# x loaded token by token and transposed by SyncE's transfers, in an attention and FFN layer on eight cores

## The chip, the cores and the metric

One Trainium2 chip, all 8 cores. Each core runs the same program on one of the 8 sequences of the batch; the cores exchange nothing. The time is device microseconds of the slowest core. In the names below TensorE is PE, VectorE is DVE, ScalarE is ACT, GpSimd is POOL and SyncE is SP; PEld is TensorE's weight load. POOL and SP issue the transfers, which 16 DMA engines carry out.

## The reference

For each sequence, x is [2048 tokens, 1024 channels] in f32, with 16 heads of 64:

```
qkv  = x @ w_qkv.T                        # q, k, v: [2048, 16, 64] each
attn = softmax(causal(q @ k.T * 64**-0.5))  # clipped, +1e-6 and +1e-8 in the normalisation
x    = layernorm(x + (attn @ v) @ w_proj.T)
P    = x @ U1                             # [2048, 256]
H    = gelu(P @ V1 + b1)                  # [2048, 4096]
x    = layernorm(x + (H @ U2) @ V2 + b2)
```

## The kernel before

There is no scheduler: each engine's program is written out by hand in the functions `pe`, `dve`, `act`, `pool` and `sp`, runs in that order, and waits on semaphores.

The first stage makes q, k and v. `x_bf` holds x channel-major in bf16: partition p of chunk cc (0 to 7) is channel 128 cc + p, and its row has all 2048 tokens. The host hands x over transposed (`xT`), so that POOL's eight loads at L707 bring one chunk each, 1 MB in f32, cast to 512 KB of bf16 on the way. Between them POOL issues the eight chunks of the q and k weights (`wqk_bf`, L709), and behind them four loads of the v weights (`wv_bf`, L712). Each chunk raises a semaphore of its own, `s_lx[cc]` or `s_lw[cc]`.

TensorE then goes through 16 slices `sl` of 128 output channels each, the q slice and the k slice of each pair of heads in turn. A slice is four quarters of 512 tokens (`hf`, `n4`), a quarter is eight matmuls over the chunks cc (L262), accumulated in PSUM. In slice 0 each matmul waits for its two chunks. ScalarE evicts half a slice at a time (L599) into `q_pairs` or `k_pairs` (`qp0` to `qp7`, `kp0` to `kp7`, 128 x 2048 bf16). From the second slice on, pieces of q k.T of finished pairs (L238, L243) are put between the quarters, and VectorE takes the row maxima from them (L507, L510). Then come 16 tiles of v, and after them the attention proper, head by head, the output projection, the layernorms and the FFN.

SP loads two small tables of biases, and then waits until ScalarE has the first tile of row maxima (`mt_sb`, L748), which it copies into `q_stage`; later it loads `x_f32` from `xT` for the residual, and stores the output. POOL copies q and k of each head into `q_stage` and `k_stage` (`qs`, L722, and `ks`, L724), and the tiles of the output projection's weights into `wp_ot` (`wpot`, L716 and L739).

Of the kernel before, what the change touches and what calls it, by code (L numbers as in the profile page):

```python
# [7 lines left out]
F32 = mybir.dt.float32  # L8
# [5 lines left out]
T = 2048  # L14
D = 1024
# [3 lines left out]
NCC = D // 128  # L19
NTT = T // 128  # L20
# [13 lines left out]
def strip_jobs(p2):  # L34

    out = []
    for i in range(NTT):
        out += [(p2, i, cb) for cb in range(i // 4 + 1)]
        if i >= 4:
            out.append((p2, i, None))  # L40
    return out
# [15 lines left out]
def build_nc():  # L57
    nc = bass.Bass("TRN2", target_bir_lowering=False)
    i_x = nc.dram_tensor("xT", [D, T], F32, kind="ExternalInput").ap()
    i_wqk = nc.dram_tensor("wqkT", [D, 2 * D], F32, kind="ExternalInput").ap()  # L60
    i_wv = nc.dram_tensor("wvT", [D, D], F32, kind="ExternalInput").ap()
    i_wp = nc.dram_tensor("wpT", [D, D], F32, kind="ExternalInput").ap()
# [10 lines left out]
    def alloc(st, name, shape, dt, side="left"):  # L73
        return st.enter_context(nc.sbuf_tensor(name, shape, dt, side=side))

    def sem(name):
        return stack.enter_context(nc.semaphore(name))
# [17 lines left out]
    q_pairs = [alloc(grpQKV, f"qp{i}", [128, T], BF16, side="right") for i in range(8)]  # L95
    k_pairs = [alloc(grpQKV, f"kp{i}", [128, T], BF16, side="right") for i in range(8)]
# [5 lines left out]
    x_bf = alloc(grpB, "x_bf", [128, NCC * T], BF16, side="right")  # L102
# [34 lines left out]
    Q_bf = [alloc(grpE, f"Q_bf{i}", [128, 1024], BF16, side="right") for i in range(2)]  # L137

    wv3 = i_wv.rearrange("(c p) o -> p c o", p=128)
    wp3 = i_wp.rearrange("(c p) o -> p c o", p=128)  # L140
    u13 = i_u1.rearrange("(c p) r -> p c r", p=128)
    u23 = i_u2.rearrange("(f p) r -> p f r", p=128)
# [5 lines left out]
    s_msk = sem("s_msk")  # L148
    s_cst = sem("s_cst")
    s_lx = [sem(f"s_lx{i}") for i in range(NCC)]  # L150
    s_lw = [sem(f"s_lw{i}") for i in range(NCC)]
    s_lv = [sem(f"s_lv{i}") for i in range(4)]
    s_grp = sem("s_grp")
# [52 lines left out]
    n = 1  # L206
# [9 lines left out]
    def pe(e):  # L216
# [32 lines left out]
        for sl in range(16):  # L249
            pair, is_q = sl // 2, sl % 2 == 0  # L250
            woff = 128 * pair + (0 if is_q else 1024)
            for hf in range(2):
                PS = PSX[hf]
                if sl > 0:
                    e.wait_ge(s_ev, 2 * (sl - 1) + hf + 1)
                for n4 in (0, 1):
                    nn = 2 * hf + n4
                    for cc in range(NCC):
                        if sl == 0:
                            e.wait_ge(s_lx[cc], 16)  # L260
                            e.wait_ge(s_lw[cc], 16)
                        mm = e.matmul(PS[:, 512 * n4:512 * n4 + 512],  # L262
                                      wqk_bf[:, cc * 2048 + woff:cc * 2048 + woff + 128],
                                      x_bf[:, cc * T + 512 * nn:cc * T + 512 * nn + 512],
                                      start=(cc == 0), stop=(cc == NCC - 1))
                    if n4 == 1:
                        mm.then_inc(s_grp, 1)
                    pump(3)
            if not is_q:
                strips.extend(strip_jobs(pair))  # L270
# [125 lines left out]
        for ot in range(NCC):  # L396
            e.wait_ge(s_wp[ot % 2], 16 * (ot // 2 + 1))
            for th in range(2):
# [4 lines left out]
                for n2 in range(2):  # L403
                    for cc in range(NCC):
                        c = 1024 * th + 512 * n2
# [13 lines left out]
        for tb in range(2):  # L419
# [3 lines left out]
            for cc in range(NCC):  # L423
                if tb == 0:
                    e.wait_ge(s_xh, cc + 1)
                for rt in range(2):
                    for hf in range(2):
                        c = 1024 * rt + 512 * hf
# [6 lines left out]
            for ft in range(33):  # L435
# [13 lines left out]
                if ft > 0:  # L449
                    f = ft - 1  # L450
                    e.wait_ge(s_hb, 32 * tb + f + 1)
                    for rt in range(2):
                        for hf in range(2):
                            c = 1024 * rt + 512 * hf
# [6 lines left out]
            for ot in range(NCC):  # L461
# [3 lines left out]
                for rt in range(2):  # L465
                    for hf in range(2):
                        c = 1024 * rt + 128 * ot
# [230 lines left out]
    def pool(e):  # L698
        for n, (t, op, fill, pattern, mul) in enumerate((
                (I_bf, ALU.not_equal, 1.0, -1, 1), (I_f32, ALU.not_equal, 1.0, -1, 1),  # L700
                (M_TU, ALU.is_ge, MASKVAL, 1, -1), (M_TL, ALU.is_ge, MASKVAL, -1, 1))):
            e.memset(t[:, :], 0.0).then_inc(s_pz, 1)
            e.wait_ge(s_pz, n + 1)
            e.affine_select(out=t[:, :], in_=t[:, :], compare_op=op, fill=fill, base=0,
                            pattern=[[pattern, 128]], channel_multiplier=mul).then_inc(s_msk, 1)
        for cc in range(NCC):
            e.dma_start(out=x_bf[:, cc * T:cc * T + T],  # L707
                        in_=i_x[128 * cc:128 * cc + 128, :]).then_inc(s_lx[cc], 16)
            e.dma_start(out=wqk_bf[:, cc * 2048:cc * 2048 + 2048],  # L709
                        in_=i_wqk[128 * cc:128 * cc + 128, :]).then_inc(s_lw[cc], 16)  # L710
        for i in range(4):
            e.dma_start(out=wv_bf[:, i * 2048:i * 2048 + 2048].rearrange("p (c o) -> p c o", c=2),  # L712
                        in_=wv3[:, 2 * i:2 * i + 2, :]).then_inc(s_lv[i], 16)
        e.wait_ge(s_vt8, 1)
        for ot in range(2):
            e.dma_start(out=wp_ot[ot][:, :].rearrange("p (c o) -> p c o", c=8),  # L716
                        in_=wp3[:, :, 128 * ot:128 * ot + 128]).then_inc(s_wp[ot], 16)
        for h in range(H):
            pair, prow = h // 2, 64 * (h % 2)
            if h >= 2:  # L720
                e.wait_ge(s_stg, NGRP * (h - 1))
            e.dma_start(out=q_stage[h % 4][0:64, :],  # L722
                        in_=q_pairs[pair][prow:prow + 64, :]).then_inc(s_sq[h % 2], 16)
            e.dma_start(out=k_stage[h % 2][0:64, :],  # L724
                        in_=k_pairs[pair][prow:prow + 64, :]).then_inc(s_sk[h % 2], 16)
        e.wait_ge(s_mul, 64)
        for dst, off, ap, c in (
                (U1_bf, 0, u13[:, :, :], 8), (V1_bf[0], 0, i_v1[0:128, 0:2048], 0),
                (V1_bf[0], 2048, i_v1[0:128, 2048:4096], 0), (V1_bf[1], 0, i_v1[128:256, 0:2048], 0),
                (V1_bf[1], 2048, i_v1[128:256, 2048:4096], 0), (U2_bf, 0, u23[:, 0:8, :], 8),  # L730
                (U2_bf, 2048, u23[:, 8:16, :], 8), (U2_bf, 4096, u23[:, 16:24, :], 8),
                (U2_bf, 6144, u23[:, 24:32, :], 8), (V2_bf, 0, v23[:, :, :], 2)):
            d = dst[:, off:off + 2048]
            if c:
                d = d.rearrange("p (c o) -> p c o", c=c)
            e.dma_start(out=d, in_=ap).then_inc(s_fw, 16)
        for ot in range(2, NCC):
            e.wait_ge(s_pj, 2 * (ot - 1))
            e.dma_start(out=wp_ot[ot % 2][:, :].rearrange("p (c o) -> p c o", c=8),  # L739
                        in_=wp3[:, :, 128 * ot:128 * ot + 128]).then_inc(s_wp[ot % 2], 16)  # L740

    def sp(e):
        e.dma_start(out=b1_sb[:, :], in_=i_b1[:, :]).then_inc(s_b, 16)
        e.dma_start(out=b2_sb[:, :], in_=i_b2[:, :]).then_inc(s_b, 16)
        for p2 in range(8):
            e.wait_ge(s_ex, 1 if p2 == 0 else ex_of[2 * p2 - 1, "mt"])
            for hh in range(2):
                e.dma_start(out=q_stage[(2 * p2 + hh) % 4][64:65, :].rearrange(  # L748
                    "o (a b) -> o a b", a=16),
                    in_=mt_sb[16 * hh:16 * hh + 16, :]).then_inc(s_mr[hh], 16)  # L750
        e.wait_ge(s_vt8, 1)
        e.wait_ge(s_mul, 64)
        for cc in range(NCC):
            e.dma_start(out=x_f32[:, cc * T:cc * T + T],
                        in_=i_x[128 * cc:128 * cc + 128, :]).then_inc(s_xf[cc], 16)
        for cc in range(NCC):
            e.wait_ge(s_nrm, 8 + cc + 1)
            e.dma_start(out=o_out[128 * cc:128 * cc + 128, :],
                        in_=x_f32[:, cc * T:cc * T + T]).then_inc(s_out[cc % 2], 16)
        e.wait_ge(s_out[0], 64)  # L760
        e.wait_ge(s_out[1], 64)
# [3 lines left out]
    @block.tensor  # L765
    def _(eng):
        pe(eng)
# [9 lines left out]
    @block.gpsimd  # L777
    def _(eng):
        pool(eng)

    @block.sync
    def _(eng):
        sp(eng)
# [37 lines left out]
```

## Time before, and how to read its profile

| | |
|---|---|
| time before, median of 2 runs | 1688.66 us (1687.23 to 1690.1) |
| profiled execution, span of the slowest core (core 5) | 1701.3 us (cores: 1681.1 to 1701.3) |
| TensorE busy in it | 1169.8 us (69%) |
| VectorE, ScalarE busy | 658.4 us (39%), 580.1 us (34%) |
| mean granted clock of core 5 | 0.734 |

The runs above are separate executions; of the profiled one the page gives the span alone, from the first instruction of a core to its last, which lies 12.6 us (0.7%) over the median of the runs. All stretches below are of the profiled execution, of core 5, in us from the span's start. Busy times are sums over a whole run whose stages have different limits, so what one stage is worth is read from its own rows: which wait ends last there. A share of the DMA engines over 1.00 means that packets' times overlap.

### The profile page before, as it was taken

How to read it: one execution, taken by the hardware profiler on the slowest of the kernel's cores; microseconds unless marked ns; L12 is line 12 of the kernel's file. 1: busy time of each engine (PE TensorE's matmuls, PEld its weight loads, DVE VectorE, ACT ScalarE, POOL GpSimd, SP SyncE). 2: the span in 40 equal slices, each digit the busy share in tenths (PEclk: the TensorE clock that was granted, in tenths of full speed). 3: DMA queues.
4: the chain of work that ended last, by engine and by line, in shares of the span. 5: the costliest groups of instructions: out<-in, count | busy, mean ns of one | idle time of the engine just before them, and what ended most of it. 6: DMA issues, size and time to landing. Idle time of an engine off the chain costs nothing.

```text
span 1701.3 us, 15682 instructions; the slowest of 8 cores (1681.1 to 1701.3 us)
## 1 busy us (share of the span) xinstructions
PE 1169.8 (69%) x4504; PEld 432.2 (25%) x4504; DVE 658.4 (39%) x1131; ACT 580.1 (34%) x660; POOL 44.6 (3%) x82
## 2 busy tenths in 40 slices
PE   0699998888888566666666666666660872899850
PEld 0233332222222222222222222222220320333310
DVE  0188887777677022222222222222240227011238
ACT  0111110000000455555555555555520132454450
POOL 3000000000000000000000000000020000000000
PEclk9999997776675766666666666666665765899965
DMA  9600000000000200000000000000049200000004
GB/s 141 107 1 1 1 1 1 1 1 1 1 1 1 38 13 13 13 13 13 13 13 13 13 13 13 13 13 13 1 145 180 27 7 0 0 1 0 1 0 197
DMA packets 23501, 44.08 MB, mean 26 GB/s; under 512 B 10368, under 2 KB 15488, under 8 KB 21376
## 3 DMA queue, kind: packets, MB, share of 16 engines
q0 software_dynamic: 20320, 26.22, 9.7%
q1 hardware_dynamic: 3104, 16.87, 2.7%
q8 instruction: 44, 0.72, 0.2%
q14 instruction: 33, 0.27, 0.1%
HBM read 44.06 MB, written 8.39 MB: 31 GB/s over the span
## 4 chain that ended last, share of the span: by engine, by line
PE 58%; DVE 15%; ACT 13%; issue 6%; DMA 4%; another core or an unknown queue 3%; POOL 1%; DVEq 0%; ACTq 0%; POOLq 0%; SPq 0%
PE PS L313 10%; PE PS L238 7%; PE PS L329 7%; PE PS L262 6%; PE PS L278 5%; ACT pt L643 5%; DVE mx_sb L510 5%; PE PS L406 4%; PE PS L444 3%; PE PS L455 3%; DMA wqk_bf<-wqkT 3%; DVE alo_sb L524 2%; PE PS L339 2%; DVE x_f L573 2%
## 5 line engine op out<-in xcount | busy, mean ns | idle before, releaser
L643 ACT ACTIVATE pt<-PS 128x1024 bf16<-128x1024 f32 (+7 forms) x384 | 283.6, 773 | 257.1 <-PE PS L313 171.7
L510 DVE TENSOR_REDUCE mx_sb<-PS 128x1 f32<-128x512 f32 (+3 forms) x576 | 317.9, 617 | 75.3 <-PE PS L238 59.7
L313 PE MATMUL PS<-qs,ks 65*128 65x512 bf16 (+3 forms) x640 | 241.1, 466 | 67.2 <-ACT pt L643 40.9
L238 PE MATMUL PS<-kp,qp 64*128 64x512 bf16 (+3 forms) x640 | 190.9, 400 | 54.2 <-DVE mx_sb L510 47.3
L329 PE MATMUL PS<-pt,vT_all 128*65 128x512 bf16 (+3 forms) x640 | 196.2, 428 | 0.0
L522 DVE CAST abf_sb<-lnw 1x1024 bf16<-1x1024 f32 x32 | 21.8, 681 | 437.2 <-ACT lnw L627 437.2
L262 PE MATMUL PS<-x_bf,wqk_bf 128*128 128x512 bf16 x512 | 124.7, 388 | 54.4 <-DMA wqk_bf<-wqkT 54.4
L339 PE MATMUL PS<-u_bf,vt_sb 1*64 1x512 bf16 x64 | 39.2, 616 | 172.1 <-DVE alo_sb L524 172.1
L313 PEld LDWEIGHTS PS<-qs,ks 65*128 65x128 bf16 x640 | 72.0, 117 | 231.8 <-issue 209.0
L406 PE MATMUL PS<-op,wpot 128*128 128x512 bf16 x256 | 72.0, 446 | 52.5 <-DMA wpot<-wpT 49.8
L278 PE MATMUL PS<-wv_bf,x_bf 128*128 128x512 bf16 x256 | 101.8, 570 | 0.0
L606 ACT ACTIVATE vT_all<-PS 128x1024 bf16<-128x1024 f32 x16 | 16.4, 1026 | 248.8 <-PE PS L278 248.8
L238 PEld LDWEIGHTS PS<-kp,qp 64*128 64x128 bf16 x640 | 47.1, 96 | 181.6 <-issue 169.4
L329 PEld LDWEIGHTS PS<-pt,vT_all 128*65 128x65 bf16 x640 | 79.3, 138 | 52.6 <-issue 31.3
L685 ACT ACTIVATE H_bf<-PS,b_sb 128x1024 bf16<-128x1024 f32 x64 | 71.1, 1113 | 42.1 <-PE PS L444 42.1
L532 DVE COPY ba_sb<-PS 64x512 f32<-64x512 f32 x64 | 44.4, 693 | 96.3 <-PE PS L343 96.1
L655 ACT ACTIVATE sqbf<-x_f 128x1024 bf16<-128x1024 f32 x32 | 32.6, 1053 | 135.3 <-DVE x_f L558 122.0
L585 DVE SCALAR_TENSOR_TENSOR x_f<-PS,b_sb,x_f 128x1024 f32<-128x1024 f32 x16 | 20.0, 1281 | 147.2 <-PE PS L468 146.7
L262 PEld LDWEIGHTS PS<-x_bf,wqk_bf 128*128 128x128 bf16 x512 | 47.4, 99 | 112.6 <-issue 67.4
L444 PE MATMUL PS<-P_bf,V_bf 128*128 128x512 bf16 x256 | 69.0, 396 | 4.5 <-ACT P_bf L678 4.5
L316 PE MATMUL PS<-M_TU,I_bf 128*128 128x128 bf16 x256 | 68.2, 266 | 0.0
L455 PE MATMUL PS<-H_bf,U_bf 128*128 128x512 bf16 x256 | 66.6, 383 | 2.0 <-ACT H_bf L685 2.0
(83 smaller groups left out, 972.2 us busy)
## 6 DMA issues: line engine op xcount, KB each, us to landing
x_f<-xT SPq DMA_DIRECT2D x8, 1024.0 KB, 17.9
out<-x_f SPq DMA_DIRECT2D x8, 1024.0 KB, 3.9
x_bf<-xT POOLq DMA_DIRECT2D x8, 512.0 KB, 26.0
wqk_bf<-wqkT POOLq DMA_DIRECT2D x8, 512.0 KB, 29.0
qs<-qp POOLq DMA_DIRECT2D x16, 256.0 KB, 3.0
ks<-kp POOLq DMA_DIRECT2D x16, 256.0 KB, 3.7
U_bf<-U POOLq DMA_DIRECT2D x5, 512.0 KB, 48.4
V_bf<-V POOLq DMA_DIRECT2D x5, 512.0 KB, 38.7
```

Of the source, the lines that this page charges most:

```text
L238: mm = e.matmul(PS[:, lo:lo + w], q_pairs[p2][prow:prow + 64, 128 * i:128 * i + 128], k_pairs[p2][prow:prow + 64, a:a + w], start=True, st ...
L262: mm = e.matmul(PS[:, 512 * n4:512 * n4 + 512], wqk_bf[:, cc * 2048 + woff:cc * 2048 + woff + 128], x_bf[:, cc * T + 512 * nn:cc * T + 512 ...
L278: mm = e.matmul(PS[:, 512 * hf:512 * hf + 512], x_bf[:, cc * T + 128 * tt:cc * T + 128 * tt + 128], wv_bf[:, cc * 1024 + 512 * hf:cc * 102 ...
L313: mm = e.matmul(PS0[:, lo:lo + w], k_stage[h % 2][:, 128 * j:128 * j + 128], q_stage[h % 4][:, cpos:cpos + w], start=True, stop=True)
L329: mm = e.matmul(PS1[0:65, pos:b], vT_all[:, 1040 * j + 65 * h:1040 * j + 65 * h + 65], pt_buf[j % 4][:, pos - 128 * j:b - 128 * j], start= ...
L339: e.matmul(PS1[0:64, a:a + 512], vt8_sb[0:1, 65 * h:65 * h + 64], u_bf[0:1, a:a + 512], start=False, stop=True, skip_group_check=True)
L406: mm = e.matmul(PS0[:, lo + 512 * n2:lo + 512 * n2 + 512], wp_ot[ot % 2][:, 128 * cc:128 * cc + 128], O_pairs[cc][:, c:c + 512], start=(cc ...
L444: mm = e.matmul(PS1[:, lo + 512 * hf:lo + 512 * hf + 512], V1_bf[rt][:, 128 * ft:128 * ft + 128], P_bf[rt][:, 512 * hf:512 * hf + 512], st ...
L455: mm = e.matmul(PS0[:, c:c + 512], U2_bf[:, f * RK + 128 * rt:f * RK + 128 * rt + 128], H_bf[f % 2][:, 512 * hf:512 * hf + 512], start=(f ...
L510: e.reduce_max(mx_sb[:, 4 * hh + cb:4 * hh + cb + 1], PS[:, lo:lo + w], axis=AX.X).then_inc(s_red, 1)
L643: e.activation(pt[:, c0:c0 + span], PS0[:, lo:lo + span], AF.Exp).then_inc(s_ex, 1)
L685: e.activation(H_bf[ft % 2][:, :], PS1[:, lo:lo + 1024], AF.Gelu_apprx_tanh, bias=b1_sb[:, ft:ft + 1]).then_inc(s_hb, 1)
```

## The change

x comes in a second time as an input, `xtok`, in its natural order [2048 tokens, 1024 channels]. POOL's eight loads at the old place fetch 256 tokens each from it, cast to bf16, into `q_pairs[4:8]` and `k_pairs[4:8]`, which nothing uses yet: partition p gets tokens p and 128 + p of the block, 1024 channels each. For each block SP waits for the load and issues two transposing transfers of 128 tokens x 1024 channels, which write the eight 128 x 128 blocks into the eight chunks of `x_bf`. `s_xt[nn]` counts the four transposes of a quarter of 512 tokens, 16 each. In slice 0 TensorE waits for a quarter's `s_xt` ahead of the quarter and, as before, for `s_lw[cc]` ahead of each matmul.

```diff
+    i_xtok = nc.dram_tensor("xtok", [T, D], F32, kind="ExternalInput").ap()
...
+    xk3 = i_xtok.rearrange("(n a p) d -> n p a d", a=2, p=128)
+    xstage = q_pairs[4:8] + k_pairs[4:8]
+    x_bf3 = x_bf[:, :].rearrange("p (c t) -> p c t", c=NCC)
...
+    s_xt = [sem(f"s_xt{i}") for i in range(4)]
... (pe)
                     nn = 2 * hf + n4
+                    if sl == 0:
+                        e.wait_ge(s_xt[nn], 64)
                     for cc in range(NCC):
                         if sl == 0:
-                            e.wait_ge(s_lx[cc], 16)
                             e.wait_ge(s_lw[cc], 16)
... (pool)
         for cc in range(NCC):
-            e.dma_start(out=x_bf[:, cc * T:cc * T + T],
-                        in_=i_x[128 * cc:128 * cc + 128, :]).then_inc(s_lx[cc], 16)
+            e.dma_start(out=xstage[cc][:, :].rearrange("p (a d) -> p a d", a=2),
+                        in_=xk3[cc]).then_inc(s_lx[cc], 16)
             e.dma_start(out=wqk_bf[:, cc * 2048:cc * 2048 + 2048],
                         in_=i_wqk[128 * cc:128 * cc + 128, :]).then_inc(s_lw[cc], 16)
... (sp)
         e.dma_start(out=b2_sb[:, :], in_=i_b2[:, :]).then_inc(s_b, 16)
+        for tt in range(NTT):
+            if tt % 2 == 0:
+                e.wait_ge(s_lx[tt // 2], 16)
+            a = 1024 * (tt % 2)
+            e.dma_start_transpose(out=x_bf3[:, :, 128 * tt:128 * tt + 128],
+                                  in_=xstage[tt // 2][:, a:a + 1024]).then_inc(s_xt[tt // 4], 16)
         for p2 in range(8):
```

SP's queue before, at its start: two bias tables, then the rows of maxima (`qs<-mt_sb`).

```order
L743 DMA b1_sb<-b1h 128x32
L744 DMA b2_sb<-b2h 128x8
L748 DMA qs0<-mt_sb 1x16x128 [waits s_ex]
L748 DMA qs1<-mt_sb 1x16x128
L748 DMA qs2<-mt_sb 1x16x128 [waits s_ex]
```

The next 13 rows of that queue are copies of `mt_sb` for the other heads.

The same place now; of the 16 transposes the first six and the last two stand here.

```order
L749 DMA b1_sb<-b1h 128x32
L750 DMA b2_sb<-b2h 128x8
L755 DMA_TRANSPOSE x_bf<-qp4 128x8x128 [waits s_lx0]
L755 DMA_TRANSPOSE x_bf<-qp4 128x8x128
L755 DMA_TRANSPOSE x_bf<-qp5 128x8x128 [waits s_lx1]
L755 DMA_TRANSPOSE x_bf<-qp5 128x8x128
L755 DMA_TRANSPOSE x_bf<-qp6 128x8x128 [waits s_lx2]
L755 DMA_TRANSPOSE x_bf<-qp6 128x8x128
...
L755 DMA_TRANSPOSE x_bf<-kp7 128x8x128 [waits s_lx7]
L755 DMA_TRANSPOSE x_bf<-kp7 128x8x128
L760 DMA qs0<-mt_sb 1x16x128 [waits s_ex]
```

The 16 transposes stand ahead of the first copy of `mt_sb`, two behind each wait for a load.

TensorE's first matmuls before, the first quarter and the start of the second, with what each waits for.

```order
L262 MATMUL PS0<-x_bf,wqk_bf 128x512 [waits s_msk,s_cst,s_lx0,s_lw0]
L262 MATMUL PS0<-x_bf,wqk_bf 128x512 [waits s_lx1,s_lw1]
L262 MATMUL PS0<-x_bf,wqk_bf 128x512 [waits s_lx2,s_lw2]
...
L262 MATMUL PS0<-x_bf,wqk_bf 128x512 [waits s_lx7,s_lw7]
L262 MATMUL PS0<-x_bf,wqk_bf 128x512 [waits s_lx0,s_lw0]
```

And now.

```order
L268 MATMUL PS0<-x_bf,wqk_bf 128x512 [waits s_msk,s_cst,s_xt0,s_lw0]
L268 MATMUL PS0<-x_bf,wqk_bf 128x512 [waits s_lw1]
L268 MATMUL PS0<-x_bf,wqk_bf 128x512 [waits s_lw2]
...
L268 MATMUL PS0<-x_bf,wqk_bf 128x512 [waits s_lw7]
L268 MATMUL PS0<-x_bf,wqk_bf 128x512 [waits s_xt1,s_lw0]
```

The wait for a chunk of x at each matmul has become one wait for a quarter's tokens ahead of its eight matmuls. POOL's queue has its instructions in the same order as before, with another source and destination in eight of them.

## Rows read from the trace of the kernel before

**Rows 1.** The chain that ended last, 0 to 200 us: start us, us, what.

```profile
11.85 46.51 DMA wqk_bf<-wqkT
58.49 16.45 PE PS L262 x65
```

**Rows 2.** Waits, 0 to 120 us: us in total, times, longest us.

```profile
ACT L599 <- PE PS L262: 62.6, 1, 62.6
...
PE PS L262 <- DMA wqk_bf<-wqkT: 54.4, 8, 15.1
```

**Rows 3.** Timeline of TensorE's weight loads, 55 to 75 us: start us, us, what.

```profile
58.46 0.10 PEld L262 LDWEIGHTS PS<-x_bf,wqk_bf 128*128 128x128 bf16 x1 [5.96 <-issue]
58.73 0.34 PEld L262 LDWEIGHTS PS<-x_bf,wqk_bf 128*128 128x128 bf16 x2 [0.16 <-issue]
59.30 0.15 PEld L262 LDWEIGHTS PS<-x_bf,wqk_bf 128*128 128x128 bf16 x1 [0.24 <-issue]
...
62.72 0.15 PEld L262 LDWEIGHTS PS<-x_bf,wqk_bf 128*128 128x128 bf16 x1 [0.28 <-issue]
63.13 11.32 PEld L262 LDWEIGHTS PS<-x_bf,wqk_bf 128*128 128x128 bf16 x53 [0.27 <-issue]
```

**Rows 4.** Lines L707 and L712, x and `wv` loads: issue ns, starts, us to landing.

```profile
L707 POOL DMA_DIRECT2D x_bf<-xT x8: 548/614/687, 3.9 to 11.3; - x8
...
DMA to landing us min/median/max: 7.3/26.0/44.3
...
L712 POOL DMA_DIRECT2D wv_bf<-wvT x4: 842/854/866, 12.4 to 14.5; - x4
```

**Rows 5.** Windows: engines' busy us (instructions), granted clock, DMA share, GB/s.

```profile
53.00:59.00 6.00, 0.52 (x3) 0.25 (x3) 0.00 (x0) 0.00 (x0) 0.00 (x0) 1.00 1.05 170
59.00:64.00 5.00, 5.00 (x16) 1.78 (x15) 0.00 (x0) 1.41 (x2) 0.00 (x0) 1.00 1.08 167
...
68.00:70.00 2.00, 2.00 (x11) 0.88 (x9) 0.00 (x0) 0.13 (x1) 0.00 (x0) 1.00 0.58 111
```

**Rows 6.** Waits of SP's own queue, whole span.

```profile
SPq L746 <- ACT mt_sb L615: 1155.4, 8, 561.2
```

**Rows 7.** L722, L724, L748 from 600 us, L739 from 1330 us, L716, in turn.

```profile
DMA to landing us min/median/max: 2.9/2.9/3.1
...
DMA to landing us min/median/max: 3.6/3.6/3.9
...
L748 SPq DMA_DIRECT2D qs<-mt_sb x14: 502/535/567, 654.9 to 1167.4; - x14
...
DMA to landing us min/median/max: 1.6/1.7/1.7
...
L739 POOL DMA_DIRECT2D wpot<-wpT x4: 873/879/1242, 1336.1 to 1366.3; - x4
...
DMA to landing us min/median/max: 4.0/4.0/4.4
...
DMA to landing us min/median/max: 4.3/6.2/8.1
```

**Rows 8.** DMA queues, 563 to 567 us, and L748's two issues there.

```profile
q0 software_dynamic: 860, 0.78, 122.8%
...
L748 SPq DMA_DIRECT2D qs<-mt_sb x2: 582/1150/1717, 563.2 to 563.9; - x2
...
DMA to landing us min/median/max: 8.2/8.4/8.5
```

**Rows 9.** DMA queues, 1262 to 1282 us: packets, MB, share of 16 engines.

```profile
q1 hardware_dynamic: 784, 5.69, 85.1%
q0 software_dynamic: 786, 0.40, 17.2%
```

**Rows 10.** Windows after the first stage, columns as in rows 5.

```profile
200.00:240.00 40.00, 36.31 (x180) 13.75 (x179) 35.36 (x76) 6.75 (x7) 0.00 (x0) 1.00 0.01 1
300.00:400.00 100.00, 84.90 (x285) 27.31 (x285) 74.21 (x174) 6.16 (x6) 0.00 (x0) 0.74 0.00 1
```

More of the change, by code:

```diff
@@ L803 @@
     xT = np.ascontiguousarray(np.transpose(np.asarray(L0_attn_x, f), (0, 2, 1)))
+    xtok = np.ascontiguousarray(np.asarray(L0_attn_x, f))
     wqkT = np.ascontiguousarray(np.asarray(L0_attn_w_qkv, f)[0:2048].T)
@@ L816 @@
     }
-    in_maps = [dict(shared, xT=np.ascontiguousarray(xT[c])) for c in range(8)]
+    in_maps = [dict(shared, xT=np.ascontiguousarray(xT[c]), xtok=xtok[c]) for c in range(8)]
     res = run_bass_kernel_spmd(nc, in_maps, core_ids=list(range(8)))
```

## The prediction, made before the changed kernel ran

> **What bounds the kernel now.** I read the chain that ended last first. For its first 200 us it names two things [rows 1]: the landing of the `wqk` loads, 46.51 us in one piece from 11.85 us, and right behind it 16.45 us of projection matmuls from 58.49 us. The waits say the same from the other side: TensorE waits 54.4 us in eight waits for `wqk_bf<-wqkT`, and ScalarE's first eviction waits 62.6 us for TensorE [rows 2]. So the first 58 us belong to the load stream, and whatever makes it longer is added to the time in full: from the first eviction on, the program is one chain of TensorE, VectorE and ScalarE with no slack that a later start could use. The remaining 1640 us are not touched by the diff, so the whole question is how much later the first slice of projections (`sl == 0`, 32 matmuls) ends.
>
> The reader is to see three more things. TensorE's first eight matmuls come one by one as `wqk` chunks land; the eighth starts at 58.49 us, then weight loads come every 0.43 us up to 62.72 us and every 0.214 us after that (53 in 11.32 us; the granted clock is 1.00 throughout, [rows 3, 5]). Counting on from the eighth, the last quarter of slice 0 (matmuls 25 to 32, tokens 1536 to 2047) starts at 63.13 + 5 x 0.214 = 64.2 us: that is when its x is really needed. The x chunks land between 3.9 + 7.3 = 11.2 us and 11.3 + 44.3 = 55.6 us, one every 6.3 us [rows 4]. And the 16 DMA engines are full meanwhile: 1.05 to 1.08 of their time is packets from 53 to 64 us, and the `wv` loads behind keep them busy until about 69 us [rows 5].
>
> **The change, part by part.**
> *The x loads.* Eight POOL loads stay eight, with the same bytes, but as rows of 1024 elements instead of 2048. `wv` is loaded in that shape today: its issue takes 0.85 us against 0.61 [rows 4], and while its rows join the stream the rate is as before (167 to 170 GB/s, [rows 5]). Extra issue on POOL: 8 x 0.24 = 1.9 us, hidden because all loads are issued by some 17 us and the engines work them off until 69 us. Only the first issue is uncovered, under 0.3 us. I put the edit at nothing.
>
> *TensorE's waits.* 32 waits on `s_lx` go, 4 on `s_xt` come. Nothing queued behind them is new; TensorE's queue is in order, so each quarter of slice 0 now stands until four transposes have landed, and ScalarE's and VectorE's first work stands behind it.
>
> *SyncE.* 16 transposes are issued ahead of the `mt_sb` rows. SyncE has nothing else to do there: its longest wait for `mt_sb`, 561.2 us, is this stretch [rows 6], and nobody waits for SyncE before it ends. An ordinary issue on its queue takes 0.5 us, 1.7 at most [rows 7, 8], so 16 take 8 to 27 us, within the 44 us over which x lands.
>
> *The transfers themselves, 16 of 256 KB, SBUF to SBUF.* This is the cost. No transposing transfer is in the trace. Two neighbours bound it [rows 7]. A 256 KB copy SBUF to SBUF in 4 KB rows (`qs`) lands in 2.9 us alone; a 4 KB transfer lands in 1.7 us, so the bytes cost 1.2 us. (`ks`, issued 0.5 us behind `qs`, lands 3.6 us after its issue, again 1.2 us later.) 256 KB in pieces of 256 bytes (`wpot`), which is the size that a 128-column block of a bf16 row has, lands in 4.0 us alone: 2.3 us. Between the ends I take the middle, 1.75 us: the pieces are small as with `wpot`, but nothing is read from DRAM, as with `qs`. All 16 then cost 19 to 37 us, mid 28.
>
> *Where it falls.* Chunk 7 lands last, just ahead of the last `wqk` chunk, so 14 of the 16 transposes work while `wqk` is still coming. The engines have no idle time there [rows 5], so these 14 push the last `wqk` chunk back by 14 x 1.2 = 17 to 14 x 2.3 = 32 us, mid 25. The last two have 64.2 - 55.6 = 8.6 us before their quarter is due, and take 1.7 + 2 x 2.3 = 6.3 us at most: hidden, worth up to 6 us if they are served late. TensorE's slow first stretch of 0.43 us spacing comes behind the last chunk as now, unchanged.
>
> Sum: +25 us. The profiled span is 1701.3 us and would become 1726; the runs' median is 1688.66, 0.7% under the span, which changes 25 us by nothing. So 1688.7 + 25 = 1714 us. That is 1.5%, inside the 2% (33.8 us) which is about what a measurement of this kernel can tell from no change.
>
> One thing follows the shift. The granted clock is 1.00 until 240 us and 0.74 on average from 300 to 400 us [rows 10]. If the fall stays at its time instead of moving with the work, 25 us of work run at 0.74: at most 25 x 0.35 = 9 us more. I take it to move with the work and keep the 9 us for the range.
>
> A price from elsewhere: the Trainium skill, "DMA: Bandwidth & Descriptors", section on latency and other measured facts, gives 261 GB/s as the effective rate of a transposing transfer. By it the 4.19 MB take an estimated 16 us and the 14 that count 14 us. No run here shows it yet.
>
> **Rivals.**
> *1. Hidden.* The packets' share above 1.00 [rows 5] means that records overlap, so part of the time is waiting for DRAM, in which SBUF copies could slip. Against it: in 1262 to 1282 us two queues share the engines, and the first one's DRAM reads do not fill them alone (0.85 and 0.17, [rows 9]); there the small records did take time. If two thirds of the 17 us at the lower bound slip in, +6 us: 1695, range 1689 to 1700. The skill's "Advanced Engine Details and Errata", section on the X-bar transpose, has transposes as fast as regular DMAs, which would speak for this end.
>
> *2. Behind the loads.* The transposes are not served beside the loads but after them. For it: at 563.2 us SyncE issued two 4 KB transfers while POOL's queue was at work; in 563 to 567 us only POOL's queue moved, 860 packets, and they landed after 8.2 to 8.5 us instead of 1.7 [rows 8]. Against it: from 1262 to 1282 us the two queues went record for record, 784 and 786 [rows 9]. But record for record is nearly as bad: the loads have few records of 4 KB, the transposes would have many of 256 bytes. Then x is complete after the loads' end: 69.2 + 19 to 37 us = 88 to 106 us, plus 1.7 us to land, against 64.2 us: +26 to +44 us, mid +35, 1724 us. It would pass 2% from 1.7 us a transpose on. The skill ("DMA: Bandwidth & Descriptors", section on queues, rings and completion order) lets an engine finish a whole packet of one queue before it turns to the next; the row of 563 us agrees in kind.
>
> *3. A slow transpose: slower than before.* If one transpose takes t, longer than the 3.15 us in which half a chunk comes in, and the transposes follow one another in SyncE's queue, that queue becomes the bound: x is complete at 11.2 + 16 t + 1.7 us. It decides for slower by over 2% when this passes 64.2 + 33.8 = 98 us, at t = 5.3 us; if the time is spent on all 16 engines, where it stretches the loads, already at 33.8 / 14 = 2.4 us. For it: the crossing of rows into columns is work that neither neighbour does, and the second `wpot` load, issued while other transfers ran, took 8.1 us to land, 6.4 over the floor [rows 7, 8]. At t = 6.4 us: 115.3 - 64.2 = +51 us, 1740. Against it: both neighbours lie below 2.4 us, and the costlier one only just.
>
> *Faster* has no mechanism: no load goes away and the last `wqk` chunk cannot come sooner.
>
> **How the numbers follow.** Forecast (stretched loads, +12 to +34) 0.40; hidden 0.16; behind the loads 0.18, half of it over 33.8 us; slow transpose 0.24; a gain from something unseen 0.02. Slower by over 2%: 0.09 + 0.24 + 0.01 from the forecast's upper edge = 0.34; faster 0.02; within 2% 0.64. The range leaves out the cheapest part of the hidden case below 1694 us (about 0.07) and the slow transpose beyond +66 us (about 0.12): 1694 to 1755. The forecast's own range is 1701 to 1723.
>
> **What would show it.** In the changed kernel, the eighth projection matmul should start near 83 us instead of 58.5, released by a `wqk` chunk, with the first `wqk` landing little changed and each later one 3.5 us further back; the two queues should show bytes side by side from 11 us on. The last `x_bf` transpose should land before 90 us, and from the first eviction on every line of the chain should have its old length. If TensorE's quarters are released by transposes instead, 4 by 4 after the `wv` loads have landed, it is rival 2; if SyncE's transposes are evenly spaced at over 3.2 us while the loads end on time, rival 3; if `wqk` lands by 62 us and the transposes land within 4 us of issue, rival 1. A changed time behind 100 us of the trace, beyond the shift, would make all four wrong.

## The result, and the profile after

The changed kernel takes 1715.26 us (1714.41 to 1716.1, 2 runs) against 1688.66 us: 26.6 us more, ratio 1.0148, 95% interval [1.0104, 1.0192]. The forecast was 1714. As the profile shows, though, the 26 us do not come the way that the forecast has them. (In some executions the cores of one die are granted a lower clock; ratios leave these out, so a median over all runs, as e1's below, can lie above its ratio.)

The profiled execution spans 1714.6 us, core 6. The chain that ended last, 0 to 200 us (start, us, what): six of its pieces.

```profile
11.12 1.91 SPq L755
...
50.21 20.95 SPq L755
...
81.23 1.33 SPq L755
...
85.43 1.29 SPq L755
86.77 3.40 DMA x_bf<-kp
90.42 7.24 PE PS L268 x25
```

Where [rows 1] had one long landing of `wqk`, the chain now goes along SyncE's queue, from one transpose (L755) to the next, up to the landing of the last one, and into the projections (L268) at 90.42 us. TensorE's timeline has its four quarters of slice 0 apart, each with what it waited for.

```profile
74.71 3.57 PE L268 MATMUL PS<-x_bf,wqk_bf 128*128 128x512 bf16 x8 [74.71 <-DMA x_bf<-qp]
79.37 3.57 PE L268 MATMUL PS<-x_bf,wqk_bf 128*128 128x512 bf16 x8 [1.08 <-DMA x_bf<-qp]
84.83 3.19 PE L268 MATMUL PS<-x_bf,wqk_bf 128*128 128x512 bf16 x8 [1.89 <-DMA x_bf<-kp]
90.42 12.21 PE L268 MATMUL PS<-x_bf,wqk_bf 128*128 128x512 bf16 x47 [2.40 <-DMA x_bf<-kp]
```

The last quarter starts at 90.42 us; before, it was 64.2 us, worked out from [rows 3]. That is the loss: 26.2 us. No quarter waits for `wqk` any more, as its last chunk has landed by 61.1 us. The lines of the x loads (L713), the `wqk` loads (L715), the `wv` loads (L718) and the transposes (L755) give issue in ns, first and last start, and landing in us:

```profile
L713 POOL DMA_DIRECT2D kp<-xtok x4: 767/784/804, 9.0 to 12.7; - x4
...
DMA to landing us min/median/max: 7.2/27.0/45.7
...
L715 POOL DMA_DIRECT2D wqk_bf<-wqkT x8: 577/626/670, 4.7 to 13.4; - x8
...
DMA to landing us min/median/max: 10.0/29.2/47.7
...
L718 POOL DMA_DIRECT2D wv_bf<-wvT x4: 816/840/848, 14.0 to 16.1; - x4
...
DMA to landing us min/median/max: 50.5/54.7/58.0
...
L755 SPq DMA_TRANSPOSE x_bf<-qp x8: 1262/3955/20952, 11.1 to 75.7; - x8
L755 SPq DMA_TRANSPOSE x_bf<-kp x8: 1291/1316/1340, 77.1 to 86.8; - x8
...
DMA to landing us min/median/max: 3.3/3.4/37.0
```

The last `wqk` chunk lands at 13.4 + 47.7 = 61.1 us (58.4 before), the last `wv` load at 16.1 + 58.0 = 74.1 us. The first eight transposes were issued between 11.1 and 75.7 us and took up to 37 us to land and SyncE up to 21 us to issue; the last eight follow one another every 1.4 us (77.1 to 86.8 us in seven steps) and land 3.4 us after their issue, the last one at 86.8 + 3.4 = 90.2 us. Why the first were so slow is in the two queues, 20 to 60 us (packets, MB, share of the 16 engines), and why the last were not, in 76 to 88 us:

```profile
q0 software_dynamic: 2569, 6.42, 95.7%
q1 hardware_dynamic: 2574, 0.64, 12.8%
...
q1 hardware_dynamic: 9197, 2.28, 103.3%
```

While both queues have work they go record for record, 2569 and 2574. A record of the loads has 2 or 4 KB, one of a transpose has 256 bytes, so the transposes move a tenth as many bytes as the loads: 0.64 MB in 40 us, two and a half transposes. Alone they move 2.28 MB in 12 us.

TensorE adds a little to the loss, as it starts slowly again after each wait. In the last quarter the weight loads come every 0.43 us up to 94.19 us and every 0.215 us from there; the granted clock is 0.61 from 90 to 94 us and 0.98 from 94 to 102.

```profile
93.76 0.15 PEld L268 LDWEIGHTS PS<-x_bf,wqk_bf 128*128 128x128 bf16 x1 [0.27 <-issue]
94.19 7.94 PEld L268 LDWEIGHTS PS<-x_bf,wqk_bf 128*128 128x128 bf16 x37 [0.28 <-issue]
```

Before, the slow stretch was over at 63.13 us [rows 3], ahead of the last quarter. So the first eviction of k starts 27.6 us later (97.5 against 69.9), 1.4 us more than the last quarter.

Behind the first stage the work is shifted and otherwise nearly the same. ScalarE's last eviction of k starts at 278.8 us instead of 251.1; the first and the last of the exponentials start 30 and 28 us later:

```profile
L643 ACT ACTIVATE pt<-PS x384: 272/861/1024, 573.1 to 1243.9; 128x1024 bf16<-128x1024 f32 x144, 128x768 bf16<-128x768 f32 x16, 128x512 bf16<-128x512 f32 x16, 128x256 bf16<-128x256 f32 x16
L599 ACT ACTIVATE kp<-PS x16: 1023/1023/1024, 69.9 to 251.1; 128x1024 bf16<-128x1024 f32 x16
```

```profile
L649 ACT ACTIVATE pt<-PS x384: 272/862/1024, 603.5 to 1271.7; 128x1024 bf16<-128x1024 f32 x144, 128x768 bf16<-128x768 f32 x16, 128x512 bf16<-128x512 f32 x16, 128x256 bf16<-128x256 f32 x16
L605 ACT ACTIVATE kp<-PS x16: 1023/1023/1023, 97.5 to 278.8; 128x1024 bf16<-128x1024 f32 x16
```

(The first fence is the kernel before, the second the changed one.) That the two profiled spans differ by 13.3 us only, and not by 26, is a matter of the execution of before that was profiled: in its output projection core 5 was granted 0.65 of the clock (1272 to 1372 us), the slowest core after had 0.76 in the like stretch (1300 to 1400 us). Core 6 of the execution of before also had 0.76 from 1272 to 1372 us, and its span is 1690.0 us against core 5's 1701.3. The columns are as in [rows 5]; core 5 before first, then after.

```profile
1272.00:1372.00 100.00, 50.18 (x197) 17.27 (x196) 19.20 (x20) 10.26 (x10) 4.75 (x5) 0.65 0.64 102
```

```profile
1300.00:1400.00 100.00, 50.85 (x237) 19.35 (x240) 22.99 (x24) 12.69 (x12) 4.74 (x5) 0.76 0.66 109
```

The medians of the runs differ by 26.6 us, about the shift of the start.

### The profile page after: what moved, and what is told of

It reads as the page before. It is cut to its first block, busy times and chain, and to the rows that moved or that the text cites. A ratio compares the mean times of both kernels' runs of the same rounds, so it can differ in the third digit from the quotient of the medians.

```text
span 1714.6 us, 15628 instructions; the slowest of 8 cores (1705.4 to 1714.6 us)
## 1 busy us (share of the span) xinstructions
PE 1152.4 (67%) x4454; PEld 429.9 (25%) x4504; DVE 658.1 (38%) x1131; ACT 580.0 (34%) x660; POOL 46.1 (3%) x82
## 2 busy tenths in 40 slices
DMA packets 41422, 48.28 MB, mean 28 GB/s; under 512 B 27264, under 2 KB 32384, under 8 KB 39296
## 4 chain that ended last, share of the span: by engine, by line
PE 55%; DVE 15%; ACT 14%; issue 6%; SPq 4%; another core or an unknown queue 3%; DMA 2%; DVEq 0%; ACTq 0%; POOL 0%; POOLq 0%
PE PS L319 10%; PE PS L243 7%; PE PS L335 6%; PE PS L268 6%; PE PS L284 5%; ACT pt L649 5%; DVE mx_sb L516 5%; SPq L755 4%; PE PS L450 3%; PE PS L461 3%; PE PS L412 3%; DVE alo_sb L530 2%; PE PS L345 2%; DVE x_f L579 2%
## 5 line engine op out<-in xcount | busy, mean ns | idle before, releaser
L268 PE MATMUL PS<-x_bf,wqk_bf 128*128 128x512 bf16 x496 | 124.6, 395 | 81.1 <-DMA x_bf<-qp 75.8
L412 PE MATMUL PS<-op,wpot 128*128 128x512 bf16 x249 | 60.5, 395 | 52.2 <-DMA wpot<-wpT 48.9
L268 PEld LDWEIGHTS PS<-x_bf,wqk_bf 128*128 128x128 bf16 x512 | 48.3, 101 | 139.3 <-issue 95.9
L513 DVE TENSOR_REDUCE m_all<-PS 128x1 f32<-128x128 f32 (+3 forms) x64 | 29.0, 488 | 119.7 <-PE PS L248 118.4
```

Of the source, the lines that this page charges most:

```text
L268: mm = e.matmul(PS[:, 512 * n4:512 * n4 + 512], wqk_bf[:, cc * 2048 + woff:cc * 2048 + woff + 128], x_bf[:, cc * T + 512 * nn:cc * T + 512 ...
L412: mm = e.matmul(PS0[:, lo + 512 * n2:lo + 512 * n2 + 512], wp_ot[ot % 2][:, 128 * cc:128 * cc + 128], O_pairs[cc][:, c:c + 512], start=(cc ...
```

## The experiments

Two accounts stand against each other. In the forecast's (S), the transposes take engine time from the loads, and the last `wqk` chunk, late by 25 us, sets the start. In rival 2's (A), the transposes hardly delay the loads, but most of them wait until POOL's queue is empty, and x sets the start. Both give about +26 us. Each batch of runs has its own runs of the kernel before: median 1690.18 us for e1 to e4, 1689.08 us for e5 to e7.

**e1, `wv` behind the transposes.** POOL waits for all 16 transposes ahead of the four `wv` loads.

```diff
+        for i in range(4):
+            e.wait_ge(s_xt[i], 64)
         for i in range(4):
             e.dma_start(out=wv_bf[...
```

> The changed kernel, but the four wv loads are issued only after all 16 transposes have landed. Theory A (behind the loads: one 256-byte record of a transpose is served per record of the load queue, so most of the transposes wait until POOL's queue is empty): the load queue is empty at about 61 us instead of 74, so the transposes run alone from there, about 14 x 1.34 = 19 us, x is complete near 80 instead of 90.2 us, and the time falls by 10 us against the changed kernel, to 1705 (1702 to 1708). Theory S (the forecast: transposes and loads share the engines and the last wqk chunk sets the end): wv stands behind the last wqk chunk in either kernel, so nothing moves, 1715.

Ratio to before 1.0104 [1.0048, 1.016], which is 1707.8 us; median of all runs 1715.2 (1701.69 to 1734.41). TensorE's last quarter, from its timeline:

```profile
77.90 11.81 PE L268 MATMUL PS<-x_bf,wqk_bf 128*128 128x512 bf16 x48 [2.74 <-DMA x_bf<-kp]
```

It starts 12.5 us sooner than in the changed kernel (90.42), though `wv` is first used after 250 us and stands behind the last `wqk` chunk. S has nothing that could do this. A's 80 us was 2 us too many. The times alone are less clear: 1.0104 against 1.0148, with intervals that overlap. The core shown (core 1) was granted 0.81 of the clock from 180 to 280 us and has lost its lead by its last eviction of k, at 279.3 us. Core 5 was granted 1.00 up to 250 us, and its last eviction of k starts at 265.1 us, where core 5 of the changed kernel has 276.9 (e1 first):

```profile
L605 ACT ACTIVATE kp<-PS x16: 1024/1024/1025, 83.8 to 265.1; 128x1024 bf16<-128x1024 f32 x16
```

```profile
L605 ACT ACTIVATE kp<-PS x16: 1024/1024/1025, 95.6 to 276.9; 128x1024 bf16<-128x1024 f32 x16
```

**e2, the transposes without anyone waiting.** The kernel before, with x loaded from `xT`, and SyncE transposing each chunk of `x_bf` into unused buffers.

```diff
+        for tt in range(NTT):
+            if tt % 2 == 0:
+                e.wait_ge(s_lx[tt // 2], 16)
+            a = 1024 * (tt % 2)
+            c0 = T * (tt // 2) + a
+            e.dma_start_transpose(
+                out=xstage[tt // 2][:, a:a + 1024].rearrange("p (c t) -> p c t", c=8),
+                in_=x_bf[:, c0:c0 + 1024]).then_inc(s_xt[tt // 4], 16)
... (pe, ahead of slice 8)
+                for i in range(4):
+                    e.wait_ge(s_xt[i], 64)
```

> The kernel before (x from xT straight into x_bf) with the same 16 transposes beside it: SyncE transposes each chunk of x_bf into unused buffers, and nobody waits for them until the ninth slice. The output is the reference's. Theory A: the loads go on nearly as before, last wqk chunk at 61 us instead of 58.4, so 1688.7 + 3 = 1692 (1689 to 1694), though all transfers of the changed kernel are there. Theory S: the loads are stretched by 25 us here too, 1714.

1691.81 us, ratio 1.0008 [0.9975, 1.0041]: no difference. TensorE's eighth matmul, and the last transposes:

```profile
58.90 16.36 PE L267 MATMUL PS<-x_bf,wqk_bf 128*128 128x512 bf16 x62 [5.94 <-DMA wqk_bf<-wqkT]
...
L755 SPq DMA_TRANSPOSE kp<-x_bf x8: 1287/1306/1333, 78.0 to 87.6; - x8
```

16 such transposes run to 91 us beside the loads of before, and the eighth matmul is late by 0.4 us (58.49 before, [rows 1]). Nearly all of the 26.6 us is therefore waiting for x, and not the stretched loads of the forecast. One thing differs from the changed kernel: the x loads of before have records of 4 KB, and fewer transposes pass beside them, 0.48 MB from 20 to 60 us against 0.64. So e2 does not say how much of the 2.7 us by which the changed kernel's last `wqk` chunk is late is due to the new shape of the x loads and how much to the transposes that it lets through.

**e3, all x loads first.** The changed kernel with the eight x loads ahead of the eight `wqk` loads (two loops instead of one).

> The changed kernel with all eight x loads issued ahead of the eight wqk loads. x chunks land by about 31 us, so SyncE may start all transposes 27 us sooner. Theory A: the wqk and wv loads still stand between, the transposes end about 16 us after the last of them as now, x complete near 90 us, no change (1713 to 1717). Theory S: the transposes run along with the wqk loads all the way, all done by the time that the last wqk chunk lands; that chunk is late by the whole 21 us of transposes at most, near 80 us, so 1705 to 1710. Theory W (SyncE's waits for the loads hold the transposes, not the engines): x complete soon after 31 + 16 x 1.34 = 53 us, the last wqk chunk decides, 1695 or less.

1715.89 us, ratio 1.0152 [1.0129, 1.0175]: the changed kernel's time. The x loads and transposes there:

```profile
L713 POOL DMA_DIRECT2D kp<-xtok x4: 741/750/758, 6.9 to 9.0; - x4
...
DMA to landing us min/median/max: 8.3/17.0/26.3
...
L756 SPq DMA_TRANSPOSE x_bf<-kp x8: 1274/1311/1344, 76.4 to 86.0; - x8
...
DMA to landing us min/median/max: 3.2/3.3/41.3
```

x has landed by 9.0 + 26.3 = 35.3 us, 23 us sooner, and the last transpose lands at 86.0 + 3.3 = 89.3 us instead of 90.2. SyncE's waits for the loads are not what holds the transposes (theory W falls); what stays is the load queue, which e1 and e5 empty sooner.

**e4, `wqk` in quarters, on the kernel before.** To see what the load stream is worth without transposes, each first `wqk` load brings the 256 + 256 columns of slices 0 to 3; the rest follows.

```diff
-            e.dma_start(out=wqk_bf[:, cc * 2048:cc * 2048 + 2048],
-                        in_=i_wqk[128 * cc:128 * cc + 128, :]).then_inc(s_lw[cc], 16)
+            e.dma_start(out=wqk_bf4[:, cc, :, 0:256],
+                        in_=wqk4[128 * cc:128 * cc + 128, :, 0:256]).then_inc(s_lw[cc], 16)
+        for qd in range(1, 4):
+            for cc in range(NCC):
+                e.dma_start(out=wqk_bf4[:, cc, :, 256 * qd:256 * qd + 256],
+                            in_=wqk4[128 * cc:128 * cc + 128, :,
+                                     256 * qd:256 * qd + 256]).then_inc(s_lq[qd], 16)
... (pe)
+            if sl in (4, 8, 12):
+                e.wait_ge(s_lq[sl // 4], 128)
```

> The kernel before with each wqk load cut to the 256 + 256 columns of the first four slices, and the other three quarters of wqk loaded behind, ahead of wv. If the first stage is worth its load stream in full, slice 0 needs x (8 of 16 MB) and a quarter of wqk (2 of 16 MB), 10 / 16 of the stream, and the first stage shortens by 15 to 20 us: 1669 to 1674. If the shorter rows (1 KB read instead of 8 KB) cost more than that, or the later quarters arrive too late for their slices, it gives 0 to 10 us.

1678.6 us, ratio 0.9942 [0.9913, 0.9971]: faster by 10 to 12 us, less than the 15 to 20 expected. The eighth matmul:

```profile
44.04 15.56 PE L267 MATMUL PS<-x_bf,wqk_bf 128*128 128x512 bf16 x65 [3.55 <-DMA wqk_bf<-wqkT]
```

The start is 14.4 us sooner; 10/16 of the stream would have put it at some 38 us (3.9 + 54.5 x 10/16). The engines move 159 GB/s from 20 to 40 us instead of 170, so part of the miss is probably the shorter rows; e7 finds another part.

**e5, e4's quarters under the changed kernel.** The other three quarters of `wqk`, and `wv`, wait for the 16 transposes.

```diff
+        for i in range(4):
+            e.wait_ge(s_xt[i], 64)
         for qd in range(1, 4):
```

> The changed kernel with wqk in quarters as in e4, and the other three quarters and wv issued only after all 16 transposes have landed. Theory A (transposes run at full rate only when POOL's queue is empty): x and the first quarter of wqk are in by about 44 us as in e4; by then 2 to 3 of the 16 transposes are done; the other 13.5 x 1.34 = 18 us and 2 us to land give x complete near 64 us, where the kernel before starts its last quarter at 64.2: level with the kernel before, 1685 to 1692, 25 us under the changed kernel. If the loads in short rows let more transposes through (one per record, and there are more records), it is the same within 2 us, since the engines' work is the same. If the deferred quarters arrive too late for slice 4, it loses what slice 4 then waits.

1689.07 us, ratio 1.0005 [0.997, 1.004]: level with the kernel before. Its last quarter:

```profile
63.56 12.02 PE L273 MATMUL PS<-x_bf,wqk_bf 128*128 128x512 bf16 x47 [3.54 <-DMA x_bf<-kp]
```

63.56 us, where A had 64 and the kernel before has 64.2. The transposes cost as much as ever, some 16 us from the last load's landing to the last transpose's in both kernels; only POOL's queue is empty 27 us sooner (14.7 + 32.3 = 47.0 us against 74.1).

**e6, shorter rows in the load queue.** The changed kernel with each `wqk` load cut in four of 512 columns.

```diff
-            e.dma_start(out=wqk_bf[:, cc * 2048:cc * 2048 + 2048],
-                        in_=i_wqk[128 * cc:128 * cc + 128, :]).then_inc(s_lw[cc], 16)
+            for r in range(4):
+                e.dma_start(out=wqk_bf[:, cc * 2048 + 512 * r:cc * 2048 + 512 * r + 512],
+                            in_=i_wqk[128 * cc:128 * cc + 128,
+                                      512 * r:512 * r + 512]).then_inc(s_lw[cc], 16)
... (pe)
-                            e.wait_ge(s_lw[cc], 16)
+                            e.wait_ge(s_lw[cc], 64)
```

> The changed kernel with each wqk load cut in four loads of 512 columns, so that the load queue has four times the records for the same wqk bytes. Theory A, record for record: 384 load records per engine up to the last wqk chunk instead of 192, so twice as many records of transposes pass beside them, 5 to 6 of the 16 transposes are landed by the end of wqk instead of 2, and wqk ends 3 to 6 us later than 61.2; x is complete near 90 us all the same, because the engines' work is the same: 1712 to 1719. Theory B, a fixed share of time or of bytes for each queue: as many transposes landed by the end of wqk as in the changed kernel (2), and wqk at 61 us.

1719.75 us, ratio 1.0161 [1.0124, 1.0198]. The queues, 20 to 60 us, and the transposes:

```profile
q0 software_dynamic: 4221, 5.23, 92.5%
q1 hardware_dynamic: 4224, 1.05, 27.0%
...
L757 SPq DMA_TRANSPOSE x_bf<-kp x8: 1259/1292/6082, 77.7 to 91.9; - x8
```

Again record for record, 4221 and 4224, and the transposes' bytes rise from a tenth to a fifth of the loads': five of them are landed when `wqk` ends, as A has it. So the rule is one of records and not of bytes or time. A's sizes were too small: `wqk` ends at 25.9 + 45.9 = 71.8 us instead of 64 to 67, and x is complete at 91.9 + 3.2 = 95.1 instead of 90, as the two queues together move less with the short rows (6.28 MB against 7.06 in these 40 us).

**e7, e4 with the later quarters held.** POOL waits for the last x and first-quarter loads ahead of the rest.

```diff
+        e.wait_ge(s_lx[NCC - 1], 16)
+        e.wait_ge(s_lw[NCC - 1], 16)
         for qd in range(1, 4):
```

> e4 with the later quarters of wqk and wv held until the last x and first-quarter wqk loads have landed. In e4 the first load of the second quarter landed at 40.8 us, ahead of the last first-quarter chunk at 43.9, so some engines were working on what is not needed yet while the slowest still had first-quarter rows. If these rows cost the slowest engine bandwidth, TensorE starts at 41 to 42 us instead of 44 and the time falls by 2 to 3 us against e4, 1674 to 1677; if not, it is e4's time, 1677 to 1680.

1674.27 us (1673.31 to 1676.12), ratio 0.9899 [0.9869, 0.9929]: faster than both kernels, 15 us under the one before and some 41 under the changed one. Against e4 it is 2 us at the start, in one profile of each; the intervals of the two times overlap. The eighth matmul:

```profile
42.07 17.14 PE L267 MATMUL PS<-x_bf,wqk_bf 128*128 128x512 bf16 x65 [2.50 <-DMA wqk_bf<-wqkT]
```

## Why the prediction's number held and its route did not

*What bounds the kernel* held: the start of slice 0's last quarter moved from 64.2 to 90.4 us, and the time by 26.6 us. e4, e5 and e7 moved that start down and the time went with it. That TensorE's slow stretch would come "as now, unchanged" missed by the 1.4 us named above.

*The step that failed* is "where it falls": the 14 transposes were to push the last `wqk` chunk back by 25 us. It was pushed back by 2.7 us, and in e2, with 16 such transposes beside the loads of before, by 0.4. The step took the engines' time to be shared by need. What the runs showed in its place is rival 2: the queues take turns by record, a load's record is 8 or 16 times as long as a transpose's in bytes, so the loads' packets still take over 90% of the engines' time (95.7%, in e6 92.5%), and 13 of the 16 transposes land after the last `wv` load (74.1 us). It is the sign that the prediction named for rival 2: transposes release the quarters, the first at 74.71 us.

*Why the number is the same.* Rival 2's sum was the end of the loads, 69.2 us, plus 16 transposes at 1.2 to 2.3 us. The transposes measured 1.4 us alone, near the lower end, which gives 69.2 + 22 + 1.7 - 64.2 = +29; the measured 26.2 lies at its lower edge. (The sum puts all 16 behind the loads; in fact three land beside them, and the loads end at 74.1 us.) The forecast's +25 is 14 x 1.75, with a price that was too high and without the `wv` loads, on which 12.5 us of the late start hang by e1. That it lies beside 26.2 is coincidence. Rival 2 had 0.18 for its chance and its middle, 1724, was too high for the same price of 1.75 us. Its evidence, [rows 8] and [rows 9], lay in the trace: 784 and 786 records were the rule itself, and the prediction noted it as "nearly as bad" and did not follow it to the end, though it contradicts the forecast's sum: up to the last `wqk` chunk an engine has 8 x 16 records of x and 8 x 8 of `wqk`, 192, and record for record 192 of a transpose's kind, where 14 transposes have 14 x 1024 / 16 = 896. [Rows 8], which seemed to say that SyncE's queue waits until POOL's is done, shows a late start instead: POOL's queue moved 808 records from 563 to 566 us and SyncE's none, but 74 and 53 from 568 to 570 us. In the changed kernel, too, the first transpose, issued at 11.1 us, has its first records between 14 and 16 us, and from 16 to 18 us the queues move 135 and 123. No run shows what the delay is.

*The x loads* were put at nothing. The last `wqk` chunk is later by 61.1 - 58.4 = 2.7 us, of which e2 gives 0.4 to the transposes beside loads of the old shape; the rest is the new shape and what passes beside it, and no run took these apart. It cost nothing, since x is later still.

*SyncE's issue* was put at 0.5 to 1.7 us each; it is 1.3 us at the least and up to 21 us while the loads run, so that the 16 issues last until 88 us and not 8 to 27 us within the landing of x. Nobody waits there for SyncE's later work, as predicted, but each transpose waits for its own issue.

*The clock's fall* moved with the work, as taken: the granted clock is 0.94 from 240 to 260 us before, and 0.99 from 266 to 286 us in the changed kernel, which still has 1.00 from 240 to 260. In the 20 us behind, it is 0.80 before and 0.59 now.

```profile
240.00:260.00 20.00, 17.36 (x84) 6.51 (x85) 17.50 (x38) 3.62 (x4) 0.00 (x0) 1.00 0.00 0
266.00:286.00 20.00, 17.73 (x84) 6.92 (x85) 15.65 (x40) 2.16 (x3) 0.00 (x0) 0.99 0.00 1
286.00:306.00 20.00, 17.81 (x50) 5.46 (x52) 14.28 (x33) 1.03 (x1) 0.00 (x0) 0.59 0.00 0
```

```profile
240.00:260.00 20.00, 17.58 (x84) 6.88 (x83) 15.65 (x39) 2.05 (x2) 0.00 (x0) 0.94 0.01 1
260.00:280.00 20.00, 16.63 (x58) 5.07 (x56) 15.14 (x35) 2.05 (x2) 0.00 (x0) 0.80 0.00 0
280.00:300.00 20.00, 17.02 (x50) 4.95 (x49) 14.53 (x32) 1.03 (x1) 0.00 (x0) 0.62 0.01 1
```

The first fence is the changed kernel, the second the one before.

*The other rivals.* Hidden (1) falls for the time, but is nearly true of the loads: e2's 1.0008. A slow transpose (3) falls: 1.4 us alone, below its 2.4 us. The price of the Trainium skill, "DMA: Bandwidth & Descriptors", section on latency and other measured facts (261 GB/s), is an estimated 1.0 us for 256 KB; alone the transposes moved 2.28 MB in 12 us, 190 GB/s, so the measured price is the higher one. By the Trainium skill, the same page, section on queues, rings and completion order, an engine takes turns between queues by packets; the trace agrees in that turns are counted in pieces and not in bytes (2569 and 2574). How many records make a turn, equal counts don't tell.

What stays open is what makes a transpose alone 1.4 us: the engines' share is 103% then and SyncE's issues, 1.3 us each, stand nearly end to end, and no run took the two apart.

## What to carry to other kernels

Where two queues share the DMA engines as POOL's and SyncE's do here, count records ahead of bytes: the queue with the short records got one of them for each long record of the other, and so most of its work came after it. A transfer that others wait for should not stand beside a queue of large loads that nobody needs yet; to hold these back started the last quarter 12.5 us sooner in e1, and to load first what the first slice needs was worth 15 us of the time in e7. And when two accounts give the same number, let a run remove the wait and keep the transfers, as e2 did: the total alone could not have told them apart.

## What the runs showed of the hardware that was not expected

A transposing transfer of 128 x 1024 bf16 moves as 256-byte records; the profile's page counts 27264 packets under 512 bytes against 10368 before, 1056 more for each of the 16. While the loads ran, SyncE got few of them off: the third was issued at 28.7 us and the fourth at 45.3, and one issue took 21 us, so anything else on SyncE would have stood behind it. Holding back loads that are not yet needed made the needed ones sooner: TensorE's eighth matmul started at 42.07 us in e7 and at 44.04 in e4, with the same first loads, in one profile of each.
